# Four PSUM banks for raw scores, paired projection weights split one block later, and three reorderings in a two-layer transformer kernel

## The diff under test

Raw scores of blocks 2 to 7 go round four banks (0, 1, 2, 7), and the small jobs are left with banks 3 and 4. For the first two tiles of block 1 the copy to SBUF no longer waits for the maximum; the maximum is taken from the copy in SBUF and waits for it. The K, Q and V weights are laid as pairs of high and low part in one tensor, so that the fourth and fifth row buffers of stage C may be written once the last K and the last Q product are done, where before they waited for the last V product. The weights are loaded to another place, with no wait for a job of stage A, and split in step 5 of block 1 where it was step 6 of block 0; the first V projection's copy (vt) waits for the split. At the end of stage B the transposes of V of block 5 come ahead of the first down product of block 7.

```diff
--- before.py
+++ after.py
@@ -674,8 +674,8 @@
         w8g = high32[:, 0:2, :, :].rearrange("p n k d -> p (n k d)").bitcast(FP8).rearrange("p (k n) -> p k n", k=NB)
         w8l = high32[:, 2, :, :].rearrange("p k d -> p (k d)").bitcast(FP8).rearrange("p (k n) -> p k n", k=NB)
         act8 = s.sb("b_act8", [P, 2, HC, BT], FP8)
-        wh = s.sb("b_wh", [P, 3, DC, P], F32R)
-        wl = s.sb("b_wl", [P, 3, DC, P], F32R)
+        both = s.sb("b_w", [P, 3, 2, DC, P], F32R)
+        wh, wl = both[:, :, 0, :, :], both[:, :, 1, :, :]
         bkq = s.sb("b_bkq", [P, 2], F32)
         xs = low32[:, 0:RING, :, :]
         x8 = early[:, 0:1024].bitcast(FP8).rearrange("p (u k t) -> p u k t", u=2, k=DC)
@@ -687,7 +687,7 @@
         xh = [high[:, 3, :, :]] * (NB - 1) + [high[:, 1, :, :]]
         xl = [low[:, 3, :, :]] * (NB - 1) + [high[:, 2, :, :]]
 
-        nat = act8[:, 1, 0:3 * DC, :].bitcast(F32).rearrange("p (n t) d -> p n t d", t=DC)
+        nat = early[:, 6656:8192].rearrange("p (n t d) -> p n t d", n=3, t=DC)
         bs = s.sb("b_bs", [P, 2, CH, 6], F32)
         mv = s.sb("b_mv", [P, 2, CH, 2], F32)
         var = s.sb("b_var", [P, 2, CH], F32)
@@ -725,7 +725,7 @@
             for j in range(pairs):
                 order += [("g", i, j)] + between[j] + [("u", i, j)] + beside[j]
         b = NB - 1
-        order += [("VT", b - 2), ("x2", b - 1, 0), ("x2", b - 1, 1), ("y", b, 0), ("V", b - 2)] + [("y", b, c) for c in chunks[1:]] + [("K", b - 1), ("Q", b - 1)]
+        order += [("VT", b - 2), ("x2", b - 1, 0), ("x2", b - 1, 1), ("V", b - 2), ("y", b, 0)] + [("y", b, c) for c in chunks[1:]] + [("K", b - 1), ("Q", b - 1)]
         order += [("x2", b, 0), ("x2", b, 1), ("VT", b - 1), ("K", b), ("V", b - 1), ("Q", b), ("VT", b), ("V", b)]
 
 
@@ -824,7 +824,6 @@
             sp.dma_start(xs[:, 1, :, :], x1_dram[1]).then_inc(x_in[1], 16)
             sp.dma_start(w8l[:, :, :].bitcast(U8), w8l_dram).then_inc(down_in, 16)
             sp.dma_start(xs[:, 2, :, :], x1_dram[2]).then_inc(x_in[2], 16)
-            wait_for(sp, 0, (prev["M"], ("o", NB - 2, CH - 1)))
             for n, w in enumerate(("Wk", "Wq", "Wv")):
                 sp.dma_start(nat[:, n, :, :], a["L1_attn_" + w].rearrange("(t p) n -> p t n", p=P)).then_inc(w_in, 16)
             for n, w in enumerate(("bk", "bq")):
@@ -855,9 +854,9 @@
             for name in names:
                 kind, b = name[0], name[1]
                 done = A.done(*name)
-                if name == ("g16", 0, 6):
+                if name == ("g16", 1, 5):
                     act.wait_ge(w_in, 16 * 5)
-                    nc.scalar.activation(wh[:, :, :, :], nat[:, :, :, :], ACT.Identity).then_inc(pro_act, 1)
+                    nc.scalar.activation(wh.rearrange("p n t d -> p n (t d)"), nat.rearrange("p n t d -> p n (t d)"), ACT.Identity).then_inc(pro_act, 1)
                 if kind in ("g16", "sq", "u16", "tanh"):
                     j = name[2]
                     n = (b * pairs + j) % 3
@@ -901,6 +900,8 @@
                     nc.scalar.activation(kqv[kind][:, b, :], bank_of(kind[0], b)[:, :], ACT.Identity, bias=bkq[:, n:n + 1]).then_inc(*done)
                 elif kind == "vt":
 
+                    if b == 0:
+                        act.wait_ge(pro_dve, 1)
                     wait_for(act, 0, (M, ("VT", b)), *([(M, ("V", b - 1))] if b else []))
                     nc.scalar.activation(vt[:, :], bank_of("VT", b)[:, :], ACT.Identity).then_inc(*done)
                 else:
@@ -911,10 +912,10 @@
             for name in names:
                 kind, b = name[0], name[1]
                 v, done = nc.vector, V.done(*name)
-                if name == ("cube", 0, 6):
+                if name == ("cube", 1, 5):
                     dve.wait_ge(pro_act, 1)
-                    v.tensor_tensor(wl[:, :, :, :].rearrange("p n t d -> p (n t d)"), nat[:, :, :, :].rearrange("p n t d -> p (n t d)"),
-                                    as_f32(wh[:, :, :, :]).rearrange("p n t d -> p (n t d)"), ALU.subtract).then_inc(pro_dve, 1)
+                    v.tensor_tensor(wl.rearrange("p n t d -> p n (t d)"), nat.rearrange("p n t d -> p n (t d)"),
+                                    as_f32(wh).rearrange("p n t d -> p n (t d)"), ALU.subtract).then_inc(pro_dve, 1)
                 if kind in first_half or kind in second_half:
                     j = name[2]
                     n = (b * pairs + j) % 3
@@ -945,8 +946,6 @@
                     needs = [(V, ("prod", b, j))]
                     if b >= 2:
                         needs.append((M, ("y", b - 2, CH - 1)))
-                    if b == 1 and j == 0:
-                        dve.wait_ge(pro_dve, 1)
                     wait_for(dve, 0, *needs)
                     v.tensor_copy(act8[:, b % 2, 2 * j:2 * j + 2, :], q.rearrange("p (a t) -> p a t", a=2), saturate=True).then_inc(*done)
                 elif kind == "y":
@@ -1293,6 +1292,8 @@
     def less_max(i, k):
         return (V if (i, k) in subs_on_dve else L, ("sub", i, k))
 
+    copied_first = [(1, 0), (1, 1)]
+
     def copied(i, k):
         return (V if (i, k) in on_dve else A, ("cp", i, k))
 
@@ -1301,7 +1302,7 @@
     for name in pe_order:
         kind, i = name[0], name[1]
         if kind == "r":
-            w, n_r = (4, 5)[n_r % 2] if n_r < 4 else 5 if n_r == 4 else n_r % (2 if n_r < 8 else 3), n_r + 1
+            w, n_r = (4, 5)[n_r % 2] if n_r < 4 else 5 if n_r == 4 else n_r % (2 if n_r < 8 else 3) if i < 2 else (0, 1, 2, 7)[n_r % 4], n_r + 1
             uses[name] = copied(*name[1:])
         elif kind == "gT":
             uses[name] = (V, ("nm", i))
@@ -1323,7 +1324,7 @@
             elif kind == "oT" and i >= NB - 2:
                 w = 7
             else:
-                w, n_m = (3, 4, 7)[n_m % 3], n_m + 1
+                w, n_m = (3, 4)[n_m % 2], n_m + 1
         banks[name] = (w,) if kind != "pv" else (5, 6) if i else (2, 3)
 
     def bank_of(*name):
@@ -1371,11 +1372,13 @@
             eng.wait_ge(spilled[home[1]], 16)
         elif home[0] == "x2":
             wait_for(eng, 0, (prev["M"], ("VT", NB - 1 if home[1] < 6 else NB - 2)))
-        needs = [(M, ("r", i, k)), (V, ("max", i, k))]
+        needs = [(M, ("r", i, k))]
+        if (i, k) not in copied_first:
+            needs.append((V, ("max", i, k)))
         if (i, k // 2) in before:
             needs.append((M, before[i, k // 2]))
         elif home[0] == "rows":
-            needs.append((prev["M"], ("y", NB - 2, CH - 1) if home[1] == 0 else ("y", NB - 1, CH - 1) if home[1] < 3 else ("VT", NB - 1)))
+            needs.append((prev["M"], ("y", NB - 2, CH - 1) if home[1] == 0 else ("y", NB - 1, CH - 1) if home[1] < 3 else ("K" if home[1] == 3 else "Q", NB - 1)))
         wait_for(eng, 0, *needs)
 
     def pool_engine(pool, names):
@@ -1477,6 +1480,8 @@
                 q0 = max(0, k - CH * i) * P
                 out, row = gm[:, i % 2, q0:], bank_of("r", i, k)[:, q0:]
                 needs = [(M, ("r", i, k))]
+                if (i, k) in copied_first:
+                    row, needs = row_of(i, k), [copied(i, k)]
                 if k:
                     needs.append((V, ("max", i, k - 1)))
                 elif i >= 2:
```

## What the kernel has to compute

```python
def attn0(x): ...      # chunked linear attention, 16 heads (stage A)
def ffn0(x, w_gating, w_linear):                       # stage B, fp8 operands
    gate = gelu(qdot(x, w_gating[0]))                  # 512 -> 2048
    return qdot(gate * qdot(x, w_gating[1]), w_linear) # 2048 -> 512
def attn1(x, Wq, bq, Wk, bk, Wv, bv, Wo, bo):          # stage C, one head of 128
    q, k, v = x @ Wq + bq, x @ Wk + bk, x @ Wv + bv
    s = where(causal, q @ k.T / sqrt(128), -inf)       # 4096 x 4096
    return (softmax(s) @ v) @ Wo + bo
def ffn1(x): ...       # base + shared LoRA + 2 of 6 routed LoRAs (stage D)
x = layernorm(x + attn0(x)); x = layernorm(x + ffn0(x))
x = layernorm(x + attn1(x)); x = layernorm(x + ffn1(x))
```

## Baseline

| what | value |
|---|---|
| median time, three runs | 1485.85 us |
| time of the profiled execution | 1483.04 us |
| its span | 1481.0 us |
| TensorE (PE) busy | 1421.1 us, 96% |
| VectorE (DVE) busy | 968.6 us, 65% |
| ScalarE (ACT) busy | 780.2 us, 53% |
| GpSimd (POOL) busy | 313.3 us, 21% |
| PE busy 900 to 950, and 950 to 1000 | 49.40 and 49.40 of 50 us each |
| PE busy 1000 to 1050 | 44.35 of 50 us |
| PE busy 1050 to 1100 | 43.16 of 50 us |

### Its profile

One profiled execution on the slowest core, in us unless ns is written; L12 is line 12 of the kernel. 1 busy time (PEld: TensorE's weight loads), 2 busy tenths in 40 slices (PEclk: granted clock), 3 DMA queues, 4 the chain that ended last, 5 costly groups with the idle time before them and its releaser, 6 DMA issues. The chain is left out here.

```text
span 1481.0 us, 24886 instructions
## 1 busy us (share of the span) xinstructions
PE 1421.1 (96%) x10064; PEld 1033.1 (70%) x10064; DVE 968.6 (65%) x1855; ACT 780.2 (53%) x1105; POOL 313.3 (21%) x199
## 2 busy tenths in 40 slices
PE   8999999999999999898999999999888899999998
PEld 6677777777777777444545555556777788888886
DVE  3345555554545456997787788786577677767665
ACT  4433433333333334788768868865456666653333
POOL 0011212121111114000000000002446676740001
PEclk9999999999999999999999999999999999999999
DMA  7203030303030233001001001001212100021112
GB/s 277 83 28 111 30 113 28 112 28 113 28 113 28 84 120 108 29 0 58 29 29 58 33 25 57 1 0 43 71 57 86 44 15 1 1 104 39 57 58 85
DMA packets 48195, 88.38 MB, mean 60 GB/s; under 512 B 7265, under 2 KB 15073, under 8 KB 46674
## 3 DMA queue, kind: packets, MB, share of 16 engines
q1 hardware_dynamic: 48082, 86.80, 17.3%
HBM read 57.43 MB, written 29.36 MB: 59 GB/s over the span
## 5 line engine op out<-in xcount | busy, mean ns | idle before, releaser
L1004 PE MATMUL psum<-early,high 128*128 128x512 fp8e4 x1024 | 233.4, 379 | 7.4 <-DVE low_r L976 4.1
L1004 PEld LDWEIGHTS psum<-early,high 128*128 128x128 fp8e4 x1024 | 97.5, 98 | 126.5 <-DVE low_r L976 5.5
L411 POOL TENSOR_TENSOR rms<-ms,mhalf 128x16 f32<-128x16 f32 x30 | 87.3, 2910 | 343.2 <-DVE ms L474 343.2
L126 PE MATMUL psum<-Qh_r,Kh 128*128 128x512 f32 (+1 forms) x272 | 111.2, 409 | 19.0 <-ACT high L1416 6.9
L1011 PE MATMUL psum<-high,b_act 128*128 128x512 fp8e4 x512 | 115.4, 379 | 1.3 <-DVE Ql_r L981 0.8
L126 PE MATMUL psum<-early_r,high_r 128*128 128x512 f32 x256 | 106.6, 416 | 5.1 <-DVE early_r L437 5.1
L1490 DVE TENSOR_TENSOR c_gm<-psum,c_gm 128x512 f32<-128x512 f32 (+2 forms) x136 | 87.2, 641 | 30.1 <-PE psum L128 13.9
L128 PE MATMUL psum<-Qh_r,Kl 128*128 128x512 f32 (+1 forms) x272 | 104.3, 384 | 0.0
L127 PE MATMUL psum<-Ql_r,Kh 128*128 128x512 f32 (+1 forms) x272 | 104.0, 382 | 0.0
L580 ACT ACTIVATE early<-psum 128x512 f32<-128x512 f32 x64 | 38.3, 598 | 122.0 <-PE psum L128 116.9
L128 PE MATMUL psum<-early_r,low_r 128*128 128x512 f32 x256 | 101.4, 396 | 0.0
(11 more groups left out here) (286 smaller groups left out, 3410.9 us busy)
## 6 DMA issues: line engine op xcount, KB each, us to landing
low<-x_dram SPq DMA_DIRECT2D x9, 1024.0 KB, 5.6
wst<-in_L_ffn_w_gating SPq DMA_DIRECT2D x16, 512.0 KB, 4.5
xs<-in_L_attn_x SPq DMA_DIRECT2D x8, 1024.0 KB, 7.3
high<-x_dram SPq DMA_DIRECT2D x8, 1024.0 KB, 6.9
xt<-in_x_turned SPq DMA_DIRECT2D x7, 1024.0 KB, 4.8
x_dram<-xs SPq DMA_DIRECT2D x7, 1024.0 KB, 4.8
x_dram<-low SPq DMA_DIRECT2D x5, 1024.0 KB, 4.3
wst<-in_L_ffn_w_linear SPq DMA_DIRECT2D x16, 256.0 KB, 4.5
```

The source lines that it names most:

```text
L126: tensor.matmul(out, hi_w, hi_x, start=first, stop=False, skip_group_check=True)
L411: nc.gpsimd.tensor_tensor(rms_of(b, c), ms_of(b, c), const["mhalf"][:, 0:H], ALU.pow).then_inc(*done)
L1004: last = t.matmul(out[:, h, :], w8g[:, tile + k, (2 * m + h) * P:(2 * m + h + 1) * P], x8[:, u, k, :], start=k == 0, stop=k == DC - 1)
```

## Timing with the edit

The kernel after took 1465.28 us (median of 4 runs, 1463.76 to 1466.05), the kernel before, run beside it, 1486.62 us (1483.54 to 1487.82). The profiled execution of the kernel after took 1466.05 us.

The account below looks back on a forecast made before the run. The prediction took TensorE, busy for 96% of the span, to bound the kernel, so only its idle time could be won. Its terms, -8 + 1 - 1.8 - 0.5 - 0.7 = -10.0 us, gave 1475.8 us, range 1468 to 1482.5 us.

Parts of the forecast that it names:

- the fourth bank: Stage C score products: a fourth bank gives each one more tile's time before needing the copy; about 8 of 11.6 us go.
- three groups of ScalarE's copies: Stage C: raw score products wait for ScalarE's copy out of their bank, 6.9 + 2.6 + 2.1 = 11.6 us.
- 6 us of idle time in each 50 us: Stage C: TensorE idles about 6 us per 50 us; no engine is full, so the waits are of latency.
- The turn of block 1: Start of block 1: copying its first two tiles first and releasing two row buffers earlier shorten it by perhaps 0.7 us.
- The split: Weight split moved to block 1, where it should be absorbed; the 1.85 us idle before block 1's transposes shrinks, about 1.8 us won.
- The V transposes ahead of the down product: End of stage B: block 7's second down product no longer waits 0.52 us; 0.5 us won.
- The small jobs on two banks: Stage C: they lie some 4 us apart and seldom wait; 1 us loss allowed, including for exponentials TensorE reaches earlier.
- the way to a slower kernel: Stage C: score waits become exponential waits, small jobs queue, the split holds a gate product; about 1490 us, chance of slower 0.04.

## Review

### Why the forecast had the direction right and half the size

**The main cause: the fourth bank, 14 us.** With the bank edit alone the kernel took 1471.84 us against 1487.8, and the 223.8 us from block 1's row maximum to block 7's became 209.6. With the bank edit alone undone they were 223.5, and the kernel took 1477.64 us, 12.4 more than the kernel after. The step of the forecast that failed is this term: it put 8 us on the bank, less 1 us given back. The mechanism was right, and the term was half its size, for two reasons. Added up, the terms of the forecast made 10.0 us; the two traces show 20.0 (13.9 + 4.9 + 1.2 + 0.0), of which 3.2 were lost again to half clock, 1.5 at the start and 1.7 at 687 us.

First, too few waits were counted. The forecast began with three groups of ScalarE's copies that the score products waited for behind 1070 us, 11.6 us, and let 8 of them go, 69%. Its 6 us of idle time in each 50 us hold for the beginning of the stage alone: from 1150 to 1300 us TensorE idled 8.4 of 150 us. The group of all first score matmuls shows the whole. Columns: busy, mean ns of one, idle before them and who ended it. The kernel before:

```profile
L126 PE MATMUL psum<-Qh_r,Kh 128*128 128x512 f32 (+1 forms) x272 | 111.2, 409 | 19.0 <-ACT high L1416 6.9 <-ACT Qh L1416 3.2 <-ACT early L1419 2.9
```

The kernel after:

```profile
L126 PE MATMUL psum<-Qh_r,Kh 128*128 128x512 f32 (+1 forms) x272 | 109.1, 401 | 3.3 <-ACT Qh L1419 1.4 <-ACT c_first_rows L1419 1.1 <-ACT low L1419 0.4
```

Of the 19.0 us, 15.7 lay between the row maxima of blocks 1 and 7. The bank edit alone left 2.6 of them, so 13.1 went, 83%, and only 1.9 came back in the products with V (4.2 to 6.2 us over the kernel). The other wait of size, 2.9 us at the turn of block 1, is not the bank's; it went with the row buffers.

Second, a wait of TensorE costs more than the idle time beside it. Over the same matmuls between the two row maxima its busy time fell by 4.5 us. Matmuls overlap: in an unbroken run one is shown with 0.39 us but starts 0.23 us behind the one before, and the first behind a wait is shown with 0.50 us and its follower starts 0.34 us later. So the last matmul ahead of a wait and the first behind it show as busy what would have overlapped. That is 0.27 us for each wait by these numbers; line 126 has 14 waits fewer between the two row maxima, which makes 3.8 of the 4.5 us, an estimate; the rest may be stops too short to leave a gap, which no row shows. The Trainium skill ("Perfetto Trace Analysis", Identifying the Most-Contended Engine) calls matmul busy time no good measure of how close TensorE is to its limit. This trace agrees: 4.5 of the 13.9 us came out of busy time, with the same matmuls.

**Why one bank was enough.** The holds are long in bursts, because VectorE works its list in order. The timeline of the kernel before at one block's turn:

```profile
1148.83 0.48 PE L126 MATMUL psum<-Qh_r,Kh 128*128 128x512 f32 x1
...
1151.68 0.69 DVE L1505 TENSOR_TENSOR c_ol<-psum,c_oh 128x512 fp32r<-128x512 f32 x1 [3.82 <-ACT c_oh L1422]
...
1152.29 1.48 DVE L1490 TENSOR_TENSOR c_gm<-psum,c_gm 128x512 f32<-128x512 f32 x2
...
1153.06 0.60 ACT L1416 ACTIVATE Qh<-psum 128x512 f32<-128x512 f32 x1 [1.42 <-DVE c_gm L1490]
...
1153.71 0.50 PE L126 MATMUL psum<-Qh_r,Kh 128*128 128x512 f32 x1 [0.76 <-ACT Qh L1416]
```

The same jobs with the bank edit alone:

```profile
1143.88 0.48 PE L126 MATMUL psum<-Qh_r,Kh 128*128 128x512 f32 x1
...
1146.73 0.69 DVE L1505 TENSOR_TENSOR c_ol<-psum,c_oh 128x512 fp32r<-128x512 f32 x1 [3.81 <-ACT c_oh L1422]
...
1147.84 0.40 PE L126 MATMUL psum<-Qh_r,Kh 128*128 128x512 f32 x1
...
1148.11 0.60 ACT L1416 ACTIVATE Qh<-psum 128x512 f32<-128x512 f32 x1 [1.42 <-DVE c_gm L1490]
```

VectorE sat 3.8 us in front of `c_ol`, which needs ScalarE's copy of the output transposes, with the maximum of the tile begun at 1148.83 us behind it. The maximum ran at 1152.29, the copy at 1153.06, and the fourth score product from there could begin only at 1153.71. With one more bank it begins 3.96 us behind the first instead of 4.88, ahead of the copy. VectorE and ScalarE are as late as they were; TensorE no longer feels it.

**The turn of block 1: 0.7 us forecast, 4.9 us in the trace and more in the clock.** The forecast took the earlier release of two row buffers for some tenths, though the kernel before shows ScalarE idle for 7.05 us at exactly that copy and TensorE waiting 2.85 us at the end of the chain behind it. It looked at the waits on score copies behind 1070 us and passed over the one large wait on line 1419. With the release alone that piece is 3.1 us shorter and the kernel took 1481.25 us, 6.5 less than the 1487.8 beside it. The difference between 3.1 and 6.5 goes with TensorE's clock: 21 of 27 runs of the kernel before had a mean granted clock of 0.994 to 0.996 and took 3.9 us longer in the median than the 6 at 0.997 to 0.998, and none of the nine runs of two kernels with the release and three score banks had the lower one. Against those 6 the release brings 2.9 us. Copying the first two tiles of block 1 first, alone, took a wait of 1.22 us out of the transposes of block 7 and brought about 2 us (ratio 0.9985, 0.9974 to 0.9997), 1.3 of them in its trace.

**The split: 1.8 us forecast, 1.2 measured.** The idle time of 1.85 us before the second group of transposes fell by 0.6 us only; the other 0.6 came 3 us earlier, where the transposes ahead of it no longer wait their 0.38 us. That the split would be absorbed in block 1 was right: nothing was lost there.

**The V transposes ahead of the down product: 0.5 us forecast, 0.0 measured.** The change moved the transposes of V of block 5 ahead of the first down product of block 7, to spare the second one a wait. The wait changed its owner: the transposes took over the bank that was still to be read for `Ql_r` and waited the 0.80 us, and the second down product then waited 0.47 us for V's copy.

**The small jobs on two banks: 1 us of loss allowed, none measured** (1487.01 us alone, ratio 0.9998, 0.9988 to 1.0007). The small jobs had been moved from three banks to two to free one for the scores. Of the way to a slower kernel that the forecast described, in which the score waits turn into waits for exponentials, 1.9 us came.

### What to carry to other kernels

When the busiest engine waits for buffers in bursts while the engines that free them have slack, one more buffer can take most of these waits (here 13.1 of 15.7 us); price it by the whole group's idle time and add TensorE's hidden restart time, here about half as much again as the idle time that went. Look for the single longest idle time of *any* in-order engine near a stage's turn, not only for TensorE's waits: a copy held up by a buffer's release holds up all that stands behind it. Moving a job past another in a rotation of banks moves its wait as well, so check whose bank it takes over.

### What the hardware showed that was not expected

With the maxima taken from SBUF, 100 of VectorE's maximum instructions had both inputs in SBUF and took 128.7 us together, 1.29 us each in the mean; with one input in PSUM the 109 full-width ones took 74.9 us in the kernel before (687 ns each). The timeline of the kernel with the copies ahead of the maxima shows one of the slow ones; the group of two took 5.39 us:

```profile
1200.70 4.56 POOL L1405 TENSOR_TENSOR low<-low,early 128x2048 f32<-128x2048 f32 x1
...
1201.09 5.39 DVE L1496 TENSOR_TENSOR c_gm<-c_rows,c_gm 128x512 f32<-128x512 f32 x2
...
1207.85 0.50 PE L126 MATMUL psum<-Qh_r,Kh 128*128 128x512 f32 x1 [4.06 <-DVE c_first_rows L1469]
```

The first of the two took 4.7 us and ran beside a GpSimd instruction that reads SBUF and had started 0.4 us earlier; the second about its usual 0.7. All 40 of the 100 that took over 0.9 us began while such a GpSimd instruction ran, and ended 0.3 to 0.6 us behind its end. The Trainium skill ("SBUF — State Buffer", Who interferes with whom) states it: a VectorE instruction with two SBUF inputs contends with a GpSimd instruction that reads SBUF, and the one that comes second is blocked for the whole of the other. This trace agrees. It is also why taking a maximum from PSUM is worth its place in the bank's hold here.

The clock was the other surprise: 3.4 to 6.8 us at 1.2 GHz at a single wait of 2.85 us, in three of the five profiled runs that have the wait.
